# Order of tile reads, expert copies and scatters at the start of the second expert layer

## What was changed

All nine first tile reads are issued ahead of every expert copy; before, four copies stood ahead of them, and ahead of the wait for the scatters. In the loop of copies a tile read follows each copy from the third on; before, one followed each of copies 4 to 6 and two followed each later one. On GpSimd, three scatters of the first part, where there were two, stand ahead of the second part's power, and the other five stand ahead of the third part's power, where before there was one between the two powers.

```diff
             expert = load_experts(1, mybir.EngineType.SP)
-            for x in range(4):
-                weights(expert, x)
             for p, (f, t0, t1) in enumerate(PARTS):
                 if f == 1:
                     sp.wait_ge(dispatched[p], 16 * (t1 - t0))
             for t in range(FIRST_ROWS):
                 rows_in(t)
             late = iter(range(FIRST_ROWS, NT))
-            for x in range(4, NX):
+            for x in range(NX):
                 weights(expert, x)
 
-                for t in islice(late, 2 if x >= NX // 2 else 1):
+                for t in islice(late, 1 if x >= 2 else 0):
                     rows_in(t)
...
             root(FIRST2)
-            dispatch(1, 0, 2)
+            dispatch(1, 0, 3)
             root(FIRST2 + 1)
-            dispatch(1, 2, 3)
+            dispatch(1, 3)
             root(FIRST2 + 2)
-            dispatch(1, 3)
             dispatch(2)
             dispatch(3)
```

## The computation

```python
def ffn(x, wr, br, W1, b1, W2, b2):
    keys = jnp.einsum('btd,d->bt', x, wr) + br
    expert_idx = jnp.mod(jnp.floor(keys).astype(jnp.int32), W1.shape[0])
    out = jnp.zeros_like(x)
    for e in range(W1.shape[0]):
        h = jax.nn.relu(jnp.einsum('btd,df->btf', x, W1[e]) + b1[e])
        y = jnp.einsum('btf,fd->btd', h, W2[e]) + b2[e]
        out = jnp.where((expert_idx == e)[..., None], y, out)
    return out

x = x + 0.5 * ffn(layernorm(x), wr, br, W1, b1, W2, b2)
x = x + attention(layernorm(x), ...)          # 16 heads, elu(q) + 1, elu(k) + 1, gated
x = x + 0.5 * ffn(layernorm(x), wr, br, W1, b1, W2, b2)
```

## The kernel as it stood

| what | before |
|---|---|
| median of 3 runs | 213.83 us (211.53 to 216.24) |
| the profiled execution's own time | 213.61 us |
| its span in the profile | 211.9 us |
| TensorE busy (matmul) | 155.7 us, 73% |
| GpSimd busy | 94.2 us, 44% |
| mean DMA rate | 146 GB/s |
| first transpose of the second layer (L576) | 157.08 us from the span's start |

### Profiler output for the unedited kernel

The page is one execution under the profiler, slowest core; times in us unless marked ns, Lnnn a source line. Parts: engine busy times, 40 slices in busy tenths (PEclk is TensorE's granted clock), DMA queues, the critical chain, the costliest instruction groups (busy, mean ns, idle before and its releaser), DMA issues.

```text
span 211.9 us, 3762 instructions
## 1 busy us (share of the span) xinstructions
PE 155.7 (73%) x1057; PEld 127.2 (60%) x1057; DVE 119.5 (56%) x613; ACT 73.2 (35%) x231; POOL 94.2 (44%) x115
## 2 busy tenths in 40 slices
PE   0008959999999995979999943009369999999910
PEld 0003419999999972347777722003139999999900
DVE  1798912353467711566997898887004546456510
ACT  2019004435344220256775560410015443534300
POOL 8050067777400007888621106777200454553750
PEclk9999996999999999799999996557999999999995
DMA  4999706779783111211179301223689647711000
GB/s 111 300 379 288 226 25 212 217 249 336 152 246 106 37 53 39 50 31 43 39 230 267 86 2 50 75 106 119 246 260 324 211 143 249 258 43 37 4 5 0
DMA packets 28133, 31.00 MB, mean 146 GB/s; under 512 B 3381, under 2 KB 21722, under 8 KB 28113
## 3 DMA queue, kind: packets, MB, share of 16 engines
q1 hardware_dynamic: 23248, 23.97, 35.9%
q0 software_dynamic: 2752, 5.74, 10.1%
q10 hardware_dynamic: 2112, 1.05, 1.7%
HBM read 12.06 MB, written 9.25 MB: 101 GB/s over the span
## 4 chain that ended last, share of the span: by engine, by line
PE 54%; DVE 16%; POOL 10%; DMA 8%; issue 5%; SPq 1%; ACT 1%; POOLq 1%
PE bank L594 20%; PE bank L604 19%; POOL yin L365 5%; PE bank L532 3%; PE bank L576 3%; DVE norm L751 2%; DMA rows<-in_L_attn_x 2%; POOL rs L351 2%; DMA sorted<-rows,pos 2%; POOL sorted L376 2%; DMA xin<-sorted 2%; PE bank L655 2%; DVE stats L745 1%; PE bank L646 1%; DMA xin<-y,source 1%
## 5 line engine op out<-in xcount | busy, mean ns | idle before, releaser
L604 PE MATMUL bank<-blocks,hid 128*128 (+1 forms) x368 | 48.0, 275 | 0.0
L604 PEld LDWEIGHTS bank<-blocks,hid 128*128 128x128 f32 x368 | 44.5, 192 | 0.0
L385 POOL DMA_INDIRECT out<-ybuf,xin x23 | 22.6, 983 | 32.6 <-DVE ybuf L1096 28.0
L532 PE MATMUL bank<-ident 128*128 128x512 f32 x46 | 27.5, 743 | 6.6 <-DMA sorted<-rows,pos 3.7
L445 ACT ACTIVATE xt<-bank 128x128 f32<-128x128 f32 x46 | 13.0, 286 | 55.2 <-PE bank L576 53.5
L358 POOL DMA_INDIRECT xin<-y,source x23 | 22.2, 963 | 20.4 <-DVE source L1014 13.7
L365 POOL DMA_INDIRECT yin<-sorted,pos x16 | 16.5, 1029 | 27.4 <-DMA sorted<-ybuf 23.6
L594 PE MATMUL bank<-xt,stage 128*128 128x128 f32 x192 | 25.4, 275 | 0.0
L594 PEld LDWEIGHTS bank<-xt,stage 128*128 128x128 f32 x192 | 23.3, 192 | 0.0
L532 PEld LDWEIGHTS bank<-ident 128*128 128x128 f32 x46 | 10.3, 238 | 20.7 <-issue 12.3
L543 PE MATMUL bank<-onehot,ones 128*128 128x128 bf16 (+3 forms) x4 | 0.9, 221 | 29.5 <-DVE onehot L832 29.5
(11 more groups left out here) (170 smaller groups left out, 254.8 us busy)
## 6 DMA issues: line engine op xcount, KB each, us to landing
stage<-blocks SPq DMA_DIRECT2D x24, 322.0 KB, 4.1
sorted<-empty_row SPq DMA_DIRECT2D x1, 2990.0 KB, 14.7
xin<-sorted SPq DMA_DIRECT2D x23, 130.0 KB, 3.4
blocks<-in_L_ffn_W SPq DMA_DIRECT2D x4, 512.0 KB, 7.9
blocks<-in_L_ffn_W SPq DMA_DIRECT2D x8, 256.0 KB, 8.3
spare<-blocks SPq DMA_DIRECT2D x6, 322.0 KB, 4.1
sorted<-ybuf SPq DMA_DIRECT2D x23, 64.0 KB, 3.8
rows<-in_L_attn_x SPq DMA_DIRECT2D x4, 256.0 KB, 3.9
```

What stands on the lines that cost most here:

```text
L385: G.indirect_dma_start(out_d.rearrange("b s d -> (b s) d"), bass.IndirectOffsetOnAxis(ap=xin[:, t % XIN, ID:ID + 1].bitcast(U32), axis=0), ...
L532: MM(bank[3][:].rearrange("p (a n) -> p a n", a=4), ident32[:], ident32[:].rearrange("p (a n) -> p a n", a=1).to_broadcast([P, 4, P]), sta ...
L604: ins = MM(y_ps[t % 2], hid[:, t % 3, c, :], second_weights(t, c), start=(c == 0), stop=(c == FC - 1))
```

## Timing with the edit

The edit saved 1.0% of the run time.

| what | before | after |
|---|---|---|
| median | 213.56 us (211.53 to 216.24) | 211.37 us (210.03 to 211.85) |
| ratio after / before | | 0.9895, 95% interval 0.9857 to 0.9934 |
| the profiled execution's own time | 213.61 us | 210.03 us |
| its span in the profile | 211.9 us | 208.3 us |
| first transpose of the second layer, from the span's start | 157.08 us | 153.50 us |

The change is worth 2.2 us by the medians; the ratio puts it at 1.05%. The two profiled executions lie 3.58 us apart, and all of that has been gained by the first transpose of the second layer (157.08 - 153.50 = 3.58). From there to the last output scatter both need the same: 202.93 - 157.08 = 45.85 us before, 199.34 - 153.50 = 45.84 us after.

The account below looks back on a forecast made before the run. The bound was a chain: GpSimd's last scatter, its landing, the first tile's read, the first transpose; no engine saturated. Landing 1.6, read 1.1 and GpSimd 0.4 made 3.1 us off 213.83: 210.7 us, range 208.4 to 213.2.

Parts of the forecast that it names:

- the largest term: Last scatter's landing: with the four copies behind the reads, 4.45 us was to become 2.8, about 1.6 saved.
- the smallest: GpSimd: third scatter fills 1.11 us of idle, but the last part's positions limit the gain to 0.4 us.
- the sum: Landing, tile 0 read and GpSimd: 1.6 + 1.1 + 0.4 = 3.1 us off 213.83, so 210.7 us.
- The read's term: Read of tile 0, 3.49 us before: loses the copies' traffic, 1.1 us saved as eight more reads follow.
- The forecast's bound of 1.5: Read of tile 0: can give at most 1.5 us, as TensorE's filler after the last landing takes 1.98.
- a landing that is slow for another reason: Last scatter's landing not slowed by the copies: time stays near 212.5 us; no chance of its own given.
- The risk named: Nine reads and fifteen copies queued together: tile 8 and later wait, about 216 us; slower by over 2%: 0.05.

Follow-up runs that it names:

- transfers' half: Kernel before with all expert copies behind the nine first tile reads, GpSimd's order as before: ratio 0.9926 (0.9885 to 0.9967), 212.04 us.
- GpSimd's half: Kernel before with only the GpSimd part of the change, transfers as before: ratio 1.0014 (0.9981 to 1.0048), 213.83 us.

## Review

### Why the time came out where it was forecast, and where the reasons were wrong

The forecast was 210.7 us, 3.1 under the 213.83 of before, from three terms: 1.6 us in the landing of the last scatter, 1.1 in the read of the first tile, 0.4 on GpSimd. Measured were 211.37 us, 2.2 under a median of 213.56 (ratio 0.9895, 0.9857 to 0.9934). That the total came out near is in part luck: the largest term names a cause that the runs refute, and the smallest gave nothing that could be measured. What stood in for them is a packet of instructions, which lengthened the landing in the profiled execution of the kernel before and not in that of the changed one, and 0.6 us of issue time in SyncE's queue, which the sum did not have.

**The main cause of the gain** is the order in SyncE's queue: the first tile reads no longer stand behind four expert copies of 322 KB. With four copies ahead, the time from the first read's start to the first transpose was 3.2 to 3.5 us in all four traces of that kind; with none it was 2.0 to 2.2 in all three. With that packet moved out of the landing of both kernels, the first transpose came 6.52 us after the last scatter's issue with the copies ahead and 4.54 with the reads ahead: 2.0 us for the order alone. The read's term was forecast at 1.1 and measured 1.33 between the profiled executions. The forecast's bound of 1.5, set by the 1.98 us of filler (matmuls whose results are not used) that TensorE still has to do after the landing, held: in the three traces without copies ahead, the first transpose follows the filler's end within 0.25 us, so a still faster read would bring little more. The transfers' half of the change by itself brought the time to a ratio of 0.9926 (0.9885 to 0.9967), GpSimd's half by itself to 1.0014 (0.9981 to 1.0048). The new order of the later copies and reads gave nothing: from the first transpose on both kernels need 45.8 us.

**The landing: the step that failed.** The prediction took the 4.45 us landing for an effect of the copies' traffic, since they are issued into the middle of it, and counted 1.6 us for taking them out. The landing did fall to 2.53 us after the change, but not for that reason. Beside the kernel's own data the DMA engines move packets that carry instructions. In each of the three traces with a long landing such a packet of 16 KB, 1.3 to 1.6 us long, ran while the scatter landed; in none of the five with a short one. With four copies in flight and no instruction packet the landing took 2.6 to 2.7 us; with no copy in flight and the packet, 4.4 us. In the kernel before, two of the scatter's data packets started only when that packet was through, and the last of the sixteen packets of 4 bytes that close it came 1.84 us behind the fifteenth (1.50 and 1.81 in the two other traces). When 48 idle matmuls were put on TensorE ahead of it, the packet came at 136.0 us in the kernel before and at 135.1 in the changed one, where without them it had come between 143.4 and 150.9, and the landing of the kernel before fell from 4.5 to 2.6 us. The Trainium skill, "DMA: Bandwidth & Descriptors", section "Queues, rings and completion order", says that a DMA engine takes turns between its queues only at packet boundaries; the record of the kernel before agrees, with 1.3 us of waiting. The Trainium skill, "Runtime: NRT & Kernel Launch", section "Instruction fetch mechanics", says that instructions are refilled in 16 KiB blocks by DMA and calls the cost mostly hidden; the size agrees, but where the block met the last landing it was not hidden there: the landing took 1.9 us longer. The forecast had named a landing that is slow for another reason as a rival, and put the time at 212.5 us for it. The other reason is what the runs show, but the rival's time did not come either: in the profiled execution of the changed kernel the packet came at 144.25 us, clear of the landing.

**What the copies cost besides the read** was missing from the sum. Where the landing is short, SyncE is still issuing copies when the scatters have landed, and the reads start 0.6 us late (3.23 against 2.6). The forecast also took it that from the first transpose on TensorE needs the same time whatever came before. With the clock at 1.00 it did: 45.85 and 45.84 us in the profiled executions. But in the two traces with four copies ahead and a short landing the granted clock fell from 1.00 to 0.50 some two microseconds into the tiles and stayed there for three, and the same stretch took 47.1 us, 1.3 more. Ahead of it TensorE had stood for 1.80 and 1.95 us without a matmul. In the profile before, where the landing was long, neither cost shows: the copies were all issued before the landing ended, and the clock stayed at 1.00. Yet TensorE stood still there for 1.82, 1.89 and 1.59 us in a row, so the length of a gap alone does not explain the fall; why it came in the one case and not in the other stays open.

So the kernel before needs nearly the same time from the last scatter to its last output scatter with the packet in the landing as without it: 53.9 and 53.7 us. The kernels with all reads ahead of the copies need 50.4 to 50.8 without it. None of them was traced with it. The changed kernel with two copies put back ahead of the wait had it, at 52.3 us, and its read (2.14) and its clock were those of the changed kernel. That makes a gain of about 1.6 us where the packet meets the landing of both, and 2.8 to 3.3 us where it meets neither; the measured 2.2 lies between. With the packet moved out of both kernels, the medians were 212.76 and 209.98 us, 2.8 apart. How often the packet meets the landing in executions without a profile was not measured, so this reading of the 2.2 stays an estimate.

**GpSimd's order.** The forecast let most of the 1.11 us of filled idle be lost in the wait for the last part's positions, and kept 0.4. The first half is right, and more was lost than forecast: the idle time came back as 0.79 us ahead of the second part's first scatter, a wait that the forecast did not count, and as 0.72 us ahead of the last part's. Each of the two starts 0.76 us after its positions are written. From the first to the last scatter it was 22.30 us before and 22.38 after in the profiled executions. Of all eight traces, the three with the old order took 22.3 to 22.8 us, the five with the new order 22.0 to 22.5: 0.3 less on average, no more than the spread. With GpSimd's half alone the time was 213.83 us, a ratio of 1.0014, so nothing of the 0.4 could be measured.

**The risk named** was that late copies would leave the ninth tile and those behind it waiting, at about 216 us. It did not come: from the first transpose to the last output scatter the changed kernel takes 45.84 us, as before. What did take 216.4 us was four copies put between the wait and the reads: they hold SyncE for 2.5 us more, and the reads still queue behind them.

### What to carry to other kernels

Put a transfer that a chain waits for ahead of those that are needed only ten microseconds later, even if the later ones could start at once: here they cost the queue's issue time and the read's time, and in two traces TensorE's clock fell behind the longer wait. Before a long landing is put down to the traffic beside it, look in the DMA queues of that stretch for a packet that isn't the kernel's own, and compare traces with and without it; a cause that overlaps in time is not yet a cause. A cost that hides behind another shows only when that other goes, so price a change in both conditions.

### What the runs showed of the hardware that was not expected

- A packet of instructions shares the DMA engines with the kernel's data: one of 16,384 bytes took 0.9 to 1.9 us and lengthened the landing of a scatter that met it by 1.9 us (4.5 against 2.6). Its place differs between traces by several microseconds (143.4 to 150.9 us for the one ahead of the second layer) and moved when 48 matmuls, with their weight loads, were added to TensorE.
- Four copies of 322 KB in flight at over 300 GB/s lengthened a landing by no more than 0.2 us (2.7 and 2.6 against 2.5 to 2.6), though reads queued behind them in the same queue took 1.2 us longer.
- From the write of a part's positions by VectorE to the start of the scatter that waits for them it takes 0.76 us (138.58 to 139.34 and 146.67 to 147.43), against 0.30 us between two scatters that wait for nothing.
- TensorE's granted clock can stay at 1.00 through gaps that precede a fall elsewhere: in the kernel before, three gaps of 1.82, 1.89 and 1.59 us followed one another without a fall, while with the packet moved out of the landing it fell to 0.50 after one of 1.95 us. The cause stays open.
